# Three-stage layer kernel: handover without a barrier, wout's product one projection later, solver steps weighted by chunk

## What was changed

- Handover: the barrier `done1` is gone. TensorE waits for the evictions and masks of the last tile, GpSimd for the last transposes. The sync engine fills the rings, and after the last v loads wo, within the last tile, ahead of its stores of v and q; the next system is loaded ahead of the last stores of k. ScalarE splits wo ahead of the first chunk instead of inside chunk 0. At the end of the last tile VectorE does the scaling and transposes ahead of the masks.
- Projection: the product with wout (`ffn_out`) comes behind projection 7 instead of in front of it, in banks 3, 4, 5, 3 instead of 6, 7, 6, 7. VectorE's adds, scales and transposes, and GpSimd's beta product, are reordered around it. `h_turned` waits for the part of the last projection that reads its slice, not for all of it.
- Recurrence: of the eight half chunks of a block, halves 1 to 4 get 1.4 shares of solver steps and halves 5, 6, 7 and 0 get 0.6. The add of wo's product (`add_out`) moves from the start of the fourth chunk to behind the low half in the third.
- Four small tiles of the last stage become slices of one (not shown).

The three functions of `stage2_loads` are the old ones of `sp_delta`, word for word.

```diff
@@
 KINDS = ("v", "q", "k")
-H_BANK, X_BANK, WIN_BANK = (3, 4, 5), (3, 4, 3, 4), 5
+H_BANK, X_BANK, WIN_BANK, OUT_BANK = (3, 4, 5), (3, 4, 3, 4), 5, (3, 4, 5, 3)
 NG = 2 * GROUPS
@@
     slots = [[] for _ in range(2 * NC * systems)]
+    room = (0.6, 1.4, 1.4, 1.4, 1.4, 0.6, 0.6, 0.6)
     turn = 1200
@@
         begin, end = max(0, 2 * (NC * (s - 1) - 8)), 2 * (NC * s - 8)
-        share = sum(w for _, _, w in steps) / (end - begin - 1)
+        share = sum(w for _, _, w in steps) / sum(room[half % 8] for half in range(begin, end - 1))
         credit, at = 0, 0
         for half in range(begin, end):
-            credit += share
+            credit += share * room[half % 8]
             while at < len(steps) and (credit > 0 or half == end - 1):
@@
         p_xt, p_ht, p_proj, p_gram = sems("p_xt p_ht p_proj p_gram")
+        p_hread = sems("p_hread")[0]
         a_y0, a_y1, a_xT, a_hi, a_relu, a_ev, a_sq, a_whi, a_wb, a_bg = sems(
@@
             return e.matmul(o, lhs[1], rhs[0], start=False, stop=last)
+        def stage2_loads(e):
+            def load_system(s, quarter):
...
+            def load_a(c):
...
+            def load_b(c):
...
+            return load_system, load_a, load_b
         def sp_project(e):
+            load_system, load_a, load_b = stage2_loads(e)
             def load_x(t):
@@
                     e.dma_start(xt_d[:, :, n, :].rearrange("c p i -> p c i"), xt0).then_inc(d_xt0, 16)
+            def fill_rings():
+                e.wait_ge(a_y1, 4 * NT)
+                e.wait_ge(p_ht, 4 * NT)
+                e.wait_ge(p_xt, 4 * NT)
+                e.wait_ge(d_xt0, 16 * GROUPS)
+                for s in (d_k, d_v, d_q, d_b):
+                    e.wait_ge(s, 16 * (NT - 1))
+                for s in (d_p, d_lts):
+                    e.wait_ge(s, GRAMS * (NT - 1))
+                for s in d_x1:
+                    e.wait_ge(s, 16 * (NT // 2))
+                for c in range(4):
+                    load_a(c)
+                    load_b(c)
+                e.wait_ge(p_win, NT)
+                e.wait_ge(v_V, 4 * NT)
+                for k in range(NF):
+                    e.dma_start(stage2[k], a["L0_attn_wo"][k * P:(k + 1) * P, :]).then_inc(d_stage[k], 16)
             load_x(0)
@@
                     store_gram(t - 1)
+                if t == NT - 1:
+                    fill_rings()
                 store_v(t)
                 store_q(t)
+            e.wait_ge(p_proj, 13 * NT)
+            for quarter in range(4):
+                load_system(1, quarter)
             store_k(NT - 1)
@@
                 for b in range(NB):
-                    bk = 6 + b % 2
+                    bk = OUT_BANK[b]
                     bank_free(bk)
@@
                                     (hT1[0][:, f, :], hT1[1][:, f, :]), f == 0, f == NF - 1)
+                    if j == 12 and f < NF - 1:
+                        m.then_inc(p_hread, 1)
                 m.then_inc(p_proj, 1)
@@
                 project(t, 6)
+                project(t, 7)
                 if t + 1 < NT:
                     ffn_out(t + 1)
-                project(t, 7)
                 if t:
@@
                 e.wait_ge(p_ht, 4 * t + f + 1)
-                if f == 0:
-                    if t:
-                        e.wait_ge(p_proj, 13 * t)
-                    else:
-                        e.wait_ge(d_w1, SMALL1)
+                if t == 0 and f == 0:
+                    e.wait_ge(d_w1, SMALL1)
+                elif t and f < NF - 1:
+                    e.wait_ge(p_hread, (NF - 1) * (t - 1) + f + 1)
+                elif t:
+                    e.wait_ge(p_proj, 13 * t)
                 e.activation(hT1[0][:, f, :], bank[h_bank(t, f)][:, :], ACT.Copy,
@@
                                                ALU.mult, ALU.add).then_inc(v_g, 1)
-            def add_ffn(t):
-                for b in range(NB):
+            def add_ffn(t, *bs):
+                for b in bs:
                     e.wait_ge(p_wout, 4 * t + b + 1)
                     e.wait_ge(v_xb, 4 * t + b + 1)
-                    e.tensor_tensor(X[t % 2][:, b, :], bank[6 + b % 2][:, :], X[t % 2][:, b, :],
+                    e.tensor_tensor(X[t % 2][:, b, :], bank[OUT_BANK[b]][:, :], X[t % 2][:, b, :],
                                     ALU.add).then_inc(v_x1, 1)
@@
                 if nxt:
-                    add_ffn(t + 1)
+                    add_ffn(t + 1, 0, 1, 2)
+                scale_k(t, 0)
+                if nxt:
+                    add_ffn(t + 1, 3)
                     for b in range(NB):
...
                     mean1(t + 1)
-                scale_k(t, 0)
                 norms(t, 1)
-                turn_v(t, 2)
+                turn_kb(t, 0)
                 if t:
...
                     shift1(t + 1)
-                turn_kb(t, 0)
+                turn_v(t, 2)
                 if nx2:
@@
                         h_low(t + 1, f)
+            scale_k(NT - 1, 2)
+            turn_k(NT - 1, 3)
+            turn_kb(NT - 1, 2)
+            norms(NT - 1, 3)
             mask(NT - 1, 2)
             mask(NT - 1, 3)
-            turn_k(NT - 1, 3)
-            scale_k(NT - 1, 2)
-            norms(NT - 1, 3)
-            turn_kb(NT - 1, 2)
             scale_k(NT - 1, 3)
@@
                 system0(t, 2)
+                beta_k(t, 0)
                 if t + 1 < NT:
                     deviation1(t + 1)
-                beta_k(t, 0)
                 root(t, 1)
@@
         def sp_delta(e):
-            def load_system(s, quarter):
...
-            def load_a(c):
...
-            def load_b(c):
...
+            load_system, load_a, load_b = stage2_loads(e)
             def load_x1(blk):
@@
                 e.dma_start(z_d[blk * P:(blk + 1) * P, :], zb[blk % 2][:, :]).then_inc(d_z[blk % 2], 16)
-            for c in range(4):
-                load_a(c)
-                load_b(c)
-            for k in range(NF):
-                e.dma_start(stage2[k], a["L0_attn_wo"][k * P:(k + 1) * P, :]).then_inc(d_stage[k], 16)
-            for quarter in range(4):
-                load_system(1, quarter)
             e.dma_start(bo[:, :], row(a["L0_attn_bo"], D)).then_inc(d_bo, 16)
@@
                 if i is not None:
+                    if i == 0:
+                        for s in (d_k, d_v, d_q, d_b):
+                            e.wait_ge(s, 16 * NT)
+                        for s in (d_p, d_lts):
+                            e.wait_ge(s, GRAMS * NT)
                     if i >= 2:
@@
                         m.then_inc(p_wo, 1)
-            e.wait_ge(done1, 5)
+            e.wait_ge(a_ev, 13 * NT)
+            e.wait_ge(v_P, NG * NT)
             e.wait_ge(o_s0, 1)
@@
                 e.activation(wo[0][:, k, :], stage2[k], ACT.Copy).then_inc(a_wohi, 1)
-            e.wait_ge(done1, 5)
+            for k in range(NF):
+                split_wo(k)
             e.wait_ge(o_s0, 1)
@@
                     high(2 * blk)
-                if c == 0:
-                    for k in range(NF):
-                        split_wo(k)
                 if at == 1 and blk:
@@
                 e.tensor_tensor(zb[i][:, :], bank[B_WO][:, :], zb[i][:, :], ALU.add).then_inc(v_z, 8)
-            e.wait_ge(done1, 5)
             e.memset(oh[0][:, :, 0:1].bitcast(F32), 0.0).then_inc(v_olo[0], 1)
@@
                 blk, at = divmod(c, 4)
-                if at == 3 and blk:
-                    add_out(blk - 1)
                 solver(c, 0)
...
                     low(2 * blk)
+                    if blk:
+                        add_out(blk - 1)
                 solver(c, 1)
@@
                 e.tensor_tensor(zb[i][:, :], zb[i][:, :], bo[:, :], ALU.add).then_inc(o_yb, 1)
-            e.wait_ge(done1, 5)
+            e.wait_ge(p_ht, 4 * NT)
             e.memset(sT[0][:, :, :], 0.0).then_inc(o_s0, 1)
@@
             sp_project(e)
-            e.wait_ge(done1, 4)
-            e.wait_ge(d_xt0, 16 * GROUPS)
-            for s in (d_k, d_v, d_q, d_b):
-                e.wait_ge(s, 16 * NT)
-            for s in (d_p, d_lts):
-                e.wait_ge(s, GRAMS * NT)
-            for s in d_x1:
-                e.wait_ge(s, 16 * (NT // 2))
-            e.drain().then_inc(done1, 1)
             sp_delta(e)
```

More of the change, by code:

```diff
@@ L140, in macaron @@
         neg_half, pos_half = cst[:, C_POW:C_POW + 4], cst[:, C_POW + 8:C_POW + 9]
-        d_cst, d_par, o_zb2, a_half, v_fold, done1, done2 = sems("d_cst d_par o_zb2 a_half v_fold done1 done2")
+        d_cst, d_par, o_zb2, a_half, v_fold, done2 = sems("d_cst d_par o_zb2 a_half v_fold done2")
         PAR = 16 * 14
@@ L238, in product @@
             return e.matmul(o, lhs[1], rhs[0], start=False, stop=last)
+        def stage2_loads(e):
+            def load_system(s, quarter):
+                r = slice(quarter * NC // 4, (quarter + 1) * NC // 4)
+                if s >= 2:
+                    e.wait_ge(v_turn, 4 * (s - 1))
+                e.dma_start(lt[:, r, :, :], lt_d[s][:, r, :, :]).then_inc(d_lt, 16)
+            def load_a(c):
+                s = c // NC
```

(28 more changed lines are left out.)

## What the kernel has to compute

```python
x = x + 0.5 * ffn(layernorm(x))
x = x + attn(layernorm(x))
x = x + 0.5 * ffn(layernorm(x))

def ffn(x):                      # D = 512, M = 64, INNER = 16
    s = x @ Win + bin_
    h = relu(s[..., None] * W1 + b1)
    return (einsum('btmh,mh->btm', h, W2) + b2) @ Wout + bout

def attn(x):
    h = rmsnorm(x, ln1_scale)
    q, k, v = h @ wq + bq, h @ wk + bk, h @ wv + bv       # 16 heads of 32
    k = k / (norm(k) + 1e-06)
    beta = sigmoid(h @ wbeta + bbeta)
    for t in tokens:                                      # per head
        delta = v_t - S @ k_t
        S = S + beta_t * outer(delta, k_t)
        o_t = S @ q_t
    x = o @ wo + bo + x
    return gelu(rmsnorm(x, ln2_scale) @ w1 + b1) @ w2 + b2 + x
```

## The kernel as it stood

| | before |
|---|---|
| median of 3 | 3223.64 us (3222.89 to 3228.33) |
| profiled execution | 3230.83 us, span 3228.9 us |
| granted TensorE clock, mean | 0.979 |
| TensorE busy | 3065.5 us (95%) |
| VectorE busy | 1933.4 us (60%) |
| ScalarE / GpSimd busy | 1420.3 us / 1226.6 us |
| first stage, handover | to about 938 us, then to about 964 us |
| recurrence, last stage | to about 1700 us, then to the end |

### Its profile

One profiled execution on the slowest core, in us unless ns is written; L12 is line 12 of the kernel. 1 busy time (PEld: TensorE's weight loads), 2 busy tenths in 40 slices (PEclk: granted clock), 3 DMA queues, 4 the chain that ended last, 5 costly groups with the idle time before them and its releaser, 6 DMA issues.

```text
span 3228.9 us, 148563 instructions
## 1 busy us (share of the span) xinstructions
PE 3065.5 (95%) x67876; PEld 2475.0 (77%) x67876; DVE 1933.4 (60%) x3190; ACT 1420.3 (44%) x3226; POOL 1226.6 (38%) x1225
## 2 busy tenths in 40 slices
PE   5999999999957999999999999999999999999998
PEld 3777677676746888888898777777777777777876
DVE  6787878878738888888613434444444444444434
ACT  5544545444413555554454334434433343444334
POOL 1336565655526776766511211212222121222211
PEclk9999999999967999999999999999999999999999
DMA  3545555555465777776672222222222222222220
GB/s 103 158 145 177 145 158 157 154 156 151 145 202 168 217 217 216 217 217 214 194 212 77 65 66 59 72 78 59 72 66 66 74 57 79 66 66 66 79 66 26
DMA packets 471353, 402.34 MB, mean 125 GB/s; under 512 B 68032, under 2 KB 391744, under 8 KB 471104
## 3 DMA queue, kind: packets, MB, share of 16 engines
q1 hardware_dynamic: 460960, 382.39, 40.4%
q10 hardware_dynamic: 10144, 16.63, 1.7%
HBM read 199.69 MB, written 153.09 MB: 109 GB/s over the span
## 4 chain that ended last, share of the span: by engine, by line
PE 59%; DVE 7%; SPq 2%; issue 2%; DMA 1%; ACT 1%; DVEq 0%; ACTq 0%
PE bank L236 14%; PE bank L238 14%; PE bank L237 14%; PE bank L1245 8%; PE bank L1330 6%; DVE tmp L1495 2%; DVE sysf L1499 2%; PE bank L1739 1%; SPq L1667 1%; PE bank L1728 1%; DVE zb L1518 1%; DVE oT_lo L1512 1%; DVE xt L1483 0%; DMA x2T<-HT 0%; DVE sysf L1474 0%
## 5 line engine op out<-in xcount | busy, mean ns | idle before, releaser
L1985 DVE TENSOR_TENSOR glo<-gl,gh 128x512 fp32r<-128x512 f32 x256 | 205.6, 803 | 715.6 <-ACT gh L1857 713.9
L1853 ACT ACTIVATE gl<-bank,b1m 128x512 f32<-128x512 f32 x256 | 175.8, 687 | 712.3 <-PE bank L238 712.3
L238 PE MATMUL bank<-w_hi,glo 128*128 128x512 f32 x1024 | 404.8, 395 | 0.0
L236 PE MATMUL bank<-h,w_hi 128*128 128x512 f32 x1024 | 403.4, 394 | 0.1
L238 PE MATMUL bank<-h,w_lo 128*128 128x512 f32 x1024 | 403.4, 394 | 0.0
L237 PE MATMUL bank<-w_lo,gh 128*128 128x512 f32 x1024 | 402.7, 393 | 0.0
L237 PE MATMUL bank<-h,w_hi 128*128 128x512 f32 x1024 | 402.2, 393 | 0.0
L236 PE MATMUL bank<-w_hi,gh 128*128 128x512 f32 x1024 | 399.8, 390 | 0.0
L1245 PE MATMUL bank<-ringA 32*32 32x32 f32 x16384 | 344.0, 196 | 15.7 <-issue 7.3
L1245 PEld LDWEIGHTS bank<-ringA 32*32 32x32 f32 x16384 | 271.7, 104 | 11.6 <-DMA ringA<-xt 6.2
L1399 ACT ACTIVATE de<-bank 128x64 f32<-128x64 f32 x512 | 114.5, 224 | 301.3 <-PE bank L1245 296.7
(11 more groups left out here) (195 smaller groups left out, 7288.4 us busy)
## 6 DMA issues: line engine op xcount, KB each, us to landing
ringB<-heads_scratch SPq DMA_DIRECT2D x256, 192.0 KB, 3.3
ringA<-heads_scratch SPq DMA_DIRECT2D x256, 128.0 KB, 2.7
x2T<-HT SPq DMA_DIRECT2D x480, 64.0 KB, 2.0
X<-in_L_attn_x SPq DMA_DIRECT2D x16, 1024.0 KB, 10.0
x_scratch<-X SPq DMA_DIRECT2D x16, 1024.0 KB, 4.5
heads_scratch<-vb SPq DMA_DIRECT2D x16, 1024.0 KB, 5.2
heads_scratch<-qk SPq DMA_DIRECT2D x16, 1024.0 KB, 6.8
heads_scratch<-kb SPq DMA_DIRECT2D x16, 1024.0 KB, 5.2
```

The lines of the kernel that those rows point to most:

```text
L236: e.matmul(o, lhs[0], rhs[0], start=first, stop=False)
L238: return e.matmul(o, lhs[1], rhs[0], start=False, stop=last)
L1853: e.activation(ordered, made, ACT.Gelu_apprx_tanh, bias=b1m[:, m:m + 1]).then_inc(a_gl, 1)
L1985: e.tensor_tensor(gh[k][1][:, :], gl[k][:, :], gh[k][0][:, :], ALU.subtract).then_inc(v_gl, 1)
```

## Forecast, written ahead of the run

The prediction took TensorE, nearly always busy, as the bound and counted its removable waits: -18 - 16 - 3 - 11 = -48 us, so 3176 us. It gave no range, only a slower rival at about 3240 us.

## Measured

Faster: a run takes 1.8% less time than it did.

| | before | after |
|---|---|---|
| median of the runs made together | 3225.98 us (3222.89 to 3229.53, 4 runs) | 3168.90 us (3166.69 to 3170.36, 4 runs) |
| ratio, 95% interval | | 0.9822 (0.9805 to 0.9839) |
| profiled execution: span | 3228.9 us | 3166.5 us |
| TensorE busy | 3065.5 us (95%) | 3037.5 us (96%) |

The account below looks back on a forecast made before the run.

Parts of the forecast that it names:

- Handover: Between last gram and first values: barrier, ring wait and the 4.66 us behind wo's splits go, values near 940.5, -16 us.
- Projection: Product with wout: most of its 22.1 us wait for g and 4.4 us for its bank is covered, -18 us.
- Recurrence: Wo's product waits 14.8 us in 25 waits for the second low half; VectorE reaches it on time, -11 us.
- the last stage: Stretch from about 1740 us to the end: stays as it is, no gain counted.
- the solving of the first system: Earlier stretch where VectorE solves the first system in fewer chunks: same total work, gains little.
- the stops marked issue stay: TensorE's stops marked "issue" and the reduced clock were assumed to stay; no size given.
- The end of the last tile: Last tile's transposes now precede the masks, which should bring the last gram forward: -3 us.
- The rival that would have made it slower: Even low halves: heavier solver shares hold VectorE about 1 us in each of 64 blocks, +64 us, about 3240 us; held unlikely.

## Afterwards

### Why the prediction was right in direction and near in size, and which of its terms missed

The kernel became 57.1 us faster, from 3225.98 to 3168.90 us, where 48 us and 3176 us were forecast. The cause is not one: four parts of the change, each taken back alone from the changed kernel, cost 11.5 us (handover), 12.9 us (projection), 14.7 us (recurrence) and 15.1 us (the place of the last stage's tiles), 54.2 us together. By the ratios to the kernel before, in each session, they are about 13, 17, 19 and 18 us, 67 together; the measured 57 lies between. The forecast total was near, but partly by luck: the kernel gained 16 us in a stage that was forecast to stay as it is. With the tiles of that stage put back where they lay, it gained 39.8 us (3223.80 to 3184.02 us) and not 48. Of the forecast terms, one was too small, two too large by the trace, one is not shown, and the last stage was absent.

- **The term that was absent: the last stage.** The prediction said that it "stays as it is". It went from 1514.1 to 1498.0 us. Merging four small tiles into one of 256 bytes moved every tile behind it by 32 bytes (from 64 to 96 bytes past a multiple of 128; this is worked out from the sizes in the program, with every tile rounded up to 32 bytes, and no run prints the addresses). With the merging alone put into the kernel before, the kernel took 3207.53 us (ratio 0.9955, 0.9940 to 0.9970) and the last stage 1499.8 us; with the merged tile narrowed so that the tiles lie where they lay, the changed kernel took 3184.02 us and the last stage 1514.2 us. The product with glo goes with it, 395, 390, 390 and 395 ns in the four kernels. The step that failed was to read a change of allocation as no change.
- **Recurrence: right mechanism, too small.** The forecast took TensorE's wait for the second low half of the output (the low parts of the last two chunks of a block) behind the first system, 14.8 us, and kept 11 of it; the solving of the first system was to gain little. Behind the first system the wait was 15.4 us, and all but 0.5 us of it went. While the first system was solved, the wait for the second low half fell from 7.4 to 1.8 us, but 4.1 us of waiting for the first low half (the first two chunks) came in, so that part gained 1.5 us, as forecast. The step that failed is the size: a discount of a quarter on a wait that went almost whole. Together the waits fell by 16.3 us (22.8 to 2.4, less 4.1). With the equal shares and the old place of the add put back the first of them was 22.1 us again, the kernel took 3183.62 us, and the stretch from the first product with wo to the first MLP product was 15.8 us longer. Against the kernel before, that stretch is 21.6 us shorter. That the other 5.8 us belong to this part of the change is not shown: three kernels with the old one took 716.3, 720.7 and 722.2 us, four with the new one 700.2, 700.5, 701.2 and 704.4. Within each kind the longer stretch had more time at the lower level of TensorE's granted clock in it: 13.7, 21.3 and 22.3 us, and 10.4, 18.0, 23.1 and 29.6 us (summed over windows of 5 us). In pairs with like clocks the new recurrence is 16 to 21 us quicker (716.3 against 700.5 us, 722.2 against 701.2).
- **Handover: right waits, given back in part.** The 10.49 us at the barrier and the 2.44 us for the ring went, and the first product of values came 11.6 us sooner behind the last Gram (11.4 by the forecast's own two times). The 4.66 us behind ScalarE's splits went too but brought nothing: TensorE's stops marked "issue", which had been 1.79, 2.79 and 2.81 us there, were 2.56, 2.91, 3.46 and 5.50 us in the first chunks, and the stretch to the first product with wo rose from 40.8 to 42.8 us. With the old handover put back, the kernel took 3180.43 us. Over the recurrence it stopped for 18.2 us in nine stops, and for 5.4 us behind the splits; the changed kernel stops for 26.1 us in eleven. By these sums the wait behind the splits stood where a stop would have been, and came back as one. The step that failed was "the stops marked issue stay". In the changed kernel they fall where the DMA engines are fullest: the stretch from 920 to 940 us,

```profile
920.00:940.00 20.00, 7.70 (x403) 6.72 (x407) 12.86 (x19) 1.96 (x9) 4.64 (x13) 0.50 1.02 317
```

  has a DMA share of 1.02 at 317 GB/s (the last two columns) and a granted clock of 0.50, the lower of the two levels. In the kernel before, the stretch of the first chunks looked so:

```profile
940.00:960.00 20.00, 6.63 (x356) 5.97 (x356) 0.31 (x3) 1.97 (x7) 0.20 (x1) 0.50 0.72 210
960.00:980.00 20.00, 7.29 (x479) 6.78 (x480) 13.58 (x18) 5.14 (x19) 3.36 (x9) 0.50 0.70 237
```

  That the fuller queues lengthen the stops is argued from this coincidence, not shown. The longest stop, 5.50 us, lies from 941.2 to 946.7 us, where the DMA share falls from 0.84 (940 to 945 us) to 0.26 (945 to 950 us), and the kernel before has a share of 1.01 from 965 to 970 us beside a stop of only 2.79 us. What the stops themselves are stays open. In the last tile's Gram 127 products lie between one stop and the next (21 and 106, then 22 and 105), and the profile has a DMA queue named "instruction"; that they are instruction loading is a guess that no run here tests.
- **Projection: right wait, less net gain in the trace.** Wout's product waited 22.1 us for g before and 4.8 us after, and the 4.4 us for its bank went. The Gram's stops marked "issue" grew from 13.4 to 23.2 us over the span (ahead of the last tile from 5.6 to 14.8 us), and 5.4 us of waits for the masks appeared. The last projection product came 11.5 us sooner, not 18. The step that failed was to count the removed waits as time saved, with nothing coming back. With this part alone put back the Gram's stops fell to 5.3 us; the last projection product came 8.8 us later, but the last Gram only 2.9 us later. That kernel took 3181.83 us, 12.9 us more. Its interval, and 17 us by the ratios, do not exclude 18.
- **The end of the last tile: not shown.** With the transposes ahead of the masks, 3 us were forecast, and the stretch from the last projection product to the last Gram is 3.7 us shorter. But the same old code took 22.6 us for it, to the Gram's end, in the kernel before and 15.2 us in the kernel that only merged the four small tiles; the changed kernel took 18.9 us. The difference is smaller than that between two executions of the old code, and no run takes this part back alone.
- **The rival that would have made it slower**, VectorE held by its heavier shares past the time at which TensorE needs the first low half, in each of 64 blocks and by 1 us, occurred twice in the whole recurrence, 4.1 us together, both times while the first system was solved:

```profile
PE bank L1280 <- DVE oT_lo L1544: 4.1, 2, 2.6
```

Reading the last stage needs care in one point. The Trainium skill says, in Perfetto Trace Analysis, "Summary: the profiler window per engine type", that the end of a TensorE instruction is an estimate; the trace agrees in that neighbouring products overlap (starts 0.23 us apart, lengths 0.39). So the cost was read from starts: averaged over the timelines of the last stage, products with glo stand 235.6 ns before the next one in the kernel before and 228.8 ns after.

### What to carry to other kernels

Where several edits come together, take the small ones that issue nothing (a tile merged, resized or moved) as changes too: on a stage of 1500 us of back-to-back 512-column products, 32 bytes were worth as much as a rebuilt handover (15.1 and 11.5 us). Where wide work is dealt out beside a recurrence, put the heavy shares behind the result that the critical engine waits for, not ahead of it, and look stretch by stretch at what comes in at the other results: here 4.1 of the 5.6 us won at one low half in the first system were lost at the other. When a wait is taken away next to stops that the profile marks "issue", expect part of it to come back there, and measure to the next landmark of the critical engine instead of to the wait's end.

### What the runs showed of the hardware

- The place of tiles in SBUF changed the pace of fp32r products with 512 columns. Averaged over some 900 starts of each kind in the last stage's timelines, distances over 300 ns left out, the distance to the next product was (ns):

| product (out of w and) | before | merged alone | changed | changed, 32 bytes narrower |
|---|---|---|---|---|
| w2 high, glo | 235.6 | 227.1 | 228.8 | 234.6 |
| w2 low, gh | 228.8 | 226.8 | 225.6 | 231.7 |
| w2 high, gh | 229.2 | 228.2 | 227.8 | 227.4 |
| w1 low, h | 232.9 | 227.8 | 229.3 | 232.7 |

- w1 and h lie ahead of the merged tile and did not move, and yet their product changed by 3.4 ns and more between the two placements. Not every product follows: the two of h with w1's high part went from 228.8 to 226.0 and from 227.9 to 228.3 ns. So it is not the own operands' place alone; which pair of tiles it is, or which other engine's accesses, stays open, and other offsets were not tried.
- The Trainium skill asks, in SBUF — State Buffer, "Operand start alignment", that an operand start at a multiple of its element size, and says that this is about legality, not speed. Both placements satisfy it here, 64 and 96 bytes past a multiple of 128, and still differ by 16 us. The same page, "SBUF: two separate sides", says that TensorE, ScalarE and VectorE's own port pair never wait on anyone. Were such waits the only way for other tiles to matter, the product of the unmoved w1 and h would have kept its pace; it went from 232.9 to 229.3 ns. What made it do so, and whether a port has any part in it, no run here shows.
